# Three of 32 tiles of exponentials added up in DRAM by accumulating DMAs

**Profiler page.** One profiled execution on the slowest core, in us unless ns is written; L12 is line 12 of the kernel. 1 busy time (PEld: TensorE's weight loads), 2 busy tenths in 40 slices (PEclk: granted clock), 3 DMA queues, 4 the chain that ended last, 5 costly groups with the idle time before them and its releaser, 6 DMA issues. The chain is left out here.

```text
span 2060.9 us, 45892 instructions
## 1 busy us (share of the span) xinstructions
PE 1830.5 (89%) x17492; PEld 893.1 (43%) x17493; DVE 1520.8 (74%) x1587; ACT 1230.7 (60%) x1517; POOL 235.4 (11%) x217
## 2 busy tenths in 40 slices
PE   6885999999999999999999999741899999999963
PEld 3442233333333333333343333541666666666641
DVE  6665999999899998998999989699533333333334
ACT  2443999898998988989989989345112211111112
POOL 5001000000000000000000000026122222222221
PEclk9998999999999999999999999755699999999985
DMA  1222000000000000000000000380011111111126
GB/s 51 61 67 57 17 9 9 17 5 21 10 10 12 10 10 15 6 20 10 9 13 9 11 13 8 128 280 0 16 36 38 36 38 36 36 36 36 36 87 180
DMA packets 54849, 77.20 MB, mean 37 GB/s; under 512 B 9120, under 2 KB 39408, under 8 KB 54672
## 3 DMA queue, kind: packets, MB, share of 16 engines
q1 hardware_dynamic: 45120, 47.21, 7.7%
q0 software_dynamic: 9552, 27.54, 4.3%
HBM read 44.04 MB, written 17.69 MB: 30 GB/s over the span
## 5 line engine op out<-in xcount | busy, mean ns | idle before, releaser
L623 DVE TENSOR_TENSOR sums<-sums,Pb 128x2048 f32<-128x2048 f32 x432 | 989.4, 2290 | 58.9 <-ACT Pb L566 45.0
L566 ACT ACTIVATE Pb<-ps 128x1024 f32<-128x1024 f32 x1024 | 961.4, 1059 | 118.6 <-PE ps L443 104.9
L443 PE MATMUL ps<-Q,K 98*32 98x512 f16 x8216 | 542.1, 383 | 52.4 <-ACT Pb L566 34.6
L452 PE MATMUL ps<-Pb,V 128*32 128x512 f32 x4096 | 531.7, 595 | 0.0
L443 PEld LDWEIGHTS ps<-Q,K 98*32 98x32 f16 x8216 | 178.9, 96 | 543.4 <-ACT Pb L566 357.1
L1045 ACT ACTIVATE sg<-ps,unscale 128x512 f32<-128x512 f32 (+1 forms) x142 | 69.6, 541 | 411.8 <-PE ps L1000 411.8
L1000 PE MATMUL ps<-WX,xt 128*128 x1704 | 272.1, 309 | 3.9 <-issue 2.0
L1014 PE MATMUL ps<-W,hT 128*128 (+1 forms) x852 | 209.6, 388 | 0.9 <-ACT hT L1050 0.9
L1000 PEld LDWEIGHTS ps<-WX,xt 128*128 128x128 f16 x1704 | 147.0, 97 | 131.2 <-issue 29.3
L452 PEld LDWEIGHTS ps<-Pb,V 128*32 128x32 f32 x4096 | 123.9, 111 | 106.1 <-issue 1.4
L1014 PEld LDWEIGHTS ps<-W,hT 128*128 128x128 f32 (+1 forms) x852 | 150.3, 189 | 39.3 <-issue 24.7
(11 more groups left out here) (192 smaller groups left out, 1348.8 us busy)
## 6 DMA issues: line engine op xcount, KB each, us to landing
WX<-in_w SPq DMA_DIRECT2D x16, 682.0 KB, 11.5
Y<-expert_out POOLq DMA_DIRECT2D x16, 512.0 KB, 5.8
K<-kl SPq DMA_DIRECT2D x96, 64.0 KB, 2.0
Q<-X SPq DMA_DIRECT2D x192, 32.0 KB, 1.8
W<-in_w SPq DMA_DIRECT2D x8, 640.0 KB
xin<-in_x SPq DMA_DIRECT2D x8, 512.0 KB, 3.5
xres<-in_x SPq DMA_DIRECT2D x8, 512.0 KB, 3.5
normed<-XH SPq DMA_DIRECT2D x4, 1024.0 KB, 14.4
```

Source lines behind the costliest of these rows:

```text
L443: m = pe.matmul(ps[r * D:(r + 1) * D, score_banks(h) + b], K8[0:KR, f * HALF + j, t * P + r * D:t * P + (r + 1) * D], Q8[0:KR, f, j, :], s ...
L452: m = pe.matmul(ps[j * D:(j + 1) * D, bank(f)], V[:, t, (f * HALF + j) * D:(f * HALF + j + 1) * D], Pb[:, i % NP, j], start=t == 0, stop=t ...
L566: s.activation(Pb[:, i % NP, 2 * a:2 * a + 2], ps[:, at:at + 2], ACT.Exp).then_inc(expd, 1)
L623: v.tensor_tensor(sums[:, f], sums[:, f], Pb[:, i % NP], ALU.add).then_inc(v_sum, 1)
```

**Timings so far.**

| | before |
|---|---|
| time, median of 3 runs | 2062.78 us |
| profiled execution, time | 2062.7 us |
| its span in the profile | 2060.9 us |
| TensorE (PE) busy | 1830.5 us, 89% |
| VectorE (DVE) busy | 1520.8 us, 74% |
| ScalarE (ACT) busy | 1230.7 us, 60% |
| GpSimd (POOL) busy | 235.4 us, 11% |
| DMA, mean over the span | 37 GB/s |
| granted TensorE clock, mean | 0.936 of 2.4 GHz |

**Reference program.**

```python
q, k = _l2norm(q), _l2norm(k)                      # 4096 positions, 32 channels, 8 heads
attn = jnp.einsum('bhsd,bhtd->bhst', q, k) * temperature[None]
attn = jax.nn.softmax(attn, axis=-1)               # sums of exponentials over 4096 keys
out = jnp.einsum('bhst,bhtd->bhsd', attn, v)
```

**Modification.** In each half, three tiles (`DMA_TILES`) are no longer added by VectorE. GpSimd issues a DMA that stores the first of them to `tile_sums` in DRAM and two DMAs that add the others to it there; a fourth adds the result to VectorE's `sums` in SBUF. ScalarE waits for the DMA of such a tile before it writes that buffer of `Pb` again, and TensorE's totals wait for the fourth. Each of the four moves 1 MB and waits for the one before it. The later work of a half moves by three steps, and three of `PE_TILES` positions change per half, but not their number.

```diff
--- before.py
+++ after.py
@@ -40,6 +40,7 @@
     out_v = out.rearrange("a (k p) h w -> p (a k) (h w)", p=P)
     normed = nc.dram_tensor("normed", (S, C), F32, kind="Internal").ap()
     expert_out = nc.dram_tensor("expert_out", (NY, C), F32, kind="Internal").ap()
+    tile_sums = nc.dram_tensor("tile_sums", (2, P, HALF * W), F32, kind="Internal").ap()
     with ExitStack() as ctx:
         def sb(name, shape, dt, c=ctx):
             return c.enter_context(nc.sbuf_tensor(name, shape, dt))
@@ -67,7 +68,7 @@
             shh = sb("shh", [P, NH, 2], F16, ab)
             q_first = sem("q_first", ab)
             phase_a(nc, ab, sb, sem, ps, x_v, wqkv, wproj, temp, rw, ident, ones, sel, rwt, wpt, K8, V, QS, shh, Q8, X1, q_first)
-            phase_b(nc, sb, sem, ps, x_v, ident, ones, sel, wpt, K8, V, QS, Q8, X1, st, mv, q_first)
+            phase_b(nc, sb, sem, ps, tile_sums, x_v, ident, ones, sel, wpt, K8, V, QS, Q8, X1, st, mv, q_first)
         phase_c(nc, sb, sem, ps, ident, rwt, X1, st, mv, w1, w2, w3, normed, expert_out, out_v)
 
 
@@ -361,21 +362,27 @@
                 spread(NW - 1)
 
 
-def phase_b(nc, sb, sem, ps, x_v, ident, ones, sel, wpt, K8, V, QS, Q8, X1, st, mv, q_first):
+def phase_b(nc, sb, sem, ps, tile_sums, x_v, ident, ones, sel, wpt, K8, V, QS, Q8, X1, st, mv, q_first):
 
     STEPS = 2 * NT
     HALVES = 2 * STEPS
     NP = 4
-    AT_TAKE, AT_TOTAL, AT_ADD = 1, 3, 4
-    AT_DEN, AT_INVERT, AT_TURN, AT_NORM = 5, 6, 8, 8
-    AT_PROJ, AT_X1, AT_SUMS = (9, 12), (11, 14), 30
-
-    PE_TILES = ((16, 20, 24, 28), (10, 16, 22, 28))
+    AT_TAKE, AT_TOTAL, AT_ADD = 1, 6, 7
+    AT_DEN, AT_INVERT, AT_TURN, AT_NORM = 8, 9, 11, 11
+    AT_PROJ, AT_X1, AT_SUMS = (12, 15), (14, 17), 30
+
+    PE_TILES = ((19, 22, 25, 28), (14, 19, 24, 28))
+    DMA_TILES = ((4, 9, 14), (4, 9, 16))
+    ND = len(DMA_TILES[0])
     SETS = 3
 
     def summed(i):
 
-        return sum(k % NT not in PE_TILES[k // NT] for k in range(i))
+        return sum(k % NT not in PE_TILES[k // NT] + DMA_TILES[k // NT] for k in range(i))
+
+    def carried(i):
+
+        return sum(k % NT in DMA_TILES[k // NT] for k in range(i))
 
     VH = summed(NT)
 
@@ -392,6 +399,7 @@
         x_in, scored, expd, pv_done, v_sum, pesum_copied, totalled, den_added, den_ps, den_rec, att_copied, att_t, att_ready, proj_ps, x1_ready, stat = [
             sem(n, c) for n in ("xr_in", "scored", "expd", "pv_done", "v_sum", "pesum_copied", "totalled", "den_added", "den_ps", "den_rec", "att_copied", "att_t",
                                 "att_ready", "proj_ps", "x1_ready", "stat")]
+        dma_sum, sums_whole = sem("dma_sum", c), sem("sums_whole", c)
 
         def bank(f):
             return 6 + f
@@ -425,6 +433,33 @@
                 sp.wait_ge(scored, HALVES * (NW - 1) + 2 * NT)
                 load_q(NW - 1, 0)
                 sp.wait_ge(x_in, 16 * NW)
+
+            @block.gpsimd
+            def _(g):
+                def half(n, f, first=False):
+                    for k, t in enumerate(DMA_TILES[f]):
+                        i = f * NT + t
+                        if k == 0 and not (first and f == 0):
+
+                            g.wait_ge(sums_whole, 16 * (2 * n + f))
+                        if k:
+                            g.wait_ge(dma_sum, 16 * (2 * ND * n + ND * f + k))
+                        g.wait_ge(expd, n * HALVES + 2 * i + 2)
+                        from_pb = Pb[:, i % NP].rearrange("p j w -> p (j w)")
+                        if k:
+                            g.dma_start(tile_sums[f], from_pb, accum_op=ALU.add).then_inc(dma_sum, 16)
+                        else:
+                            g.dma_start(tile_sums[f], from_pb).then_inc(dma_sum, 16)
+                    g.wait_ge(dma_sum, 16 * (2 * ND * n + ND * (f + 1)))
+                    g.wait_ge(v_sum, (2 * n + f + 1) * VH)
+                    g.dma_start(sums[:, f].rearrange("p j w -> p (j w)"), tile_sums[f], accum_op=ALU.add).then_inc(sums_whole, 16)
+
+                half(0, 0, first=True)
+                half(0, 1)
+                for n in range(1, NW):
+                    half(n, 0)
+                    half(n, 1)
+                g.wait_ge(sums_whole, 16 * 2 * NW)
 
             @block.tensor
             def _(pe):
@@ -461,7 +496,7 @@
                     m.then_inc(pv_done, 1)
 
                 def total(n, f):
-                    pe.wait_ge(v_sum, (2 * n + f + 1) * VH)
+                    pe.wait_ge(sums_whole, 16 * (2 * n + f + 1))
                     pe.wait_ge(att_copied, 2 * n + f + 1)
                     for j in range(HALF):
                         m = pe.matmul(ps[j * D:(j + 1) * D, bank(f)], ones[:, 0:D], sums[:, f, j], start=True, stop=True)
@@ -558,7 +593,10 @@
                         if i >= NP or not first:
 
                             s.wait_ge(pv_done, n * STEPS + i - NP + 1)
-                            if (i - NP) % NT not in PE_TILES[(i - NP) % STEPS // NT]:
+                            of, ot = divmod((i - NP) % STEPS, NT)
+                            if ot in DMA_TILES[of]:
+                                s.wait_ge(dma_sum, 16 * (2 * ND * n + (carried(i - NP + 1) if i >= NP else carried(i - NP + 1 + STEPS) - 2 * ND)))
+                            elif ot not in PE_TILES[of]:
                                 s.wait_ge(v_sum, 2 * VH * n + (summed(i - NP + 1) if i >= NP else summed(i - NP + 1 + STEPS) - 2 * VH))
                         for a in range(2):
                             s.wait_ge(scored, n * HALVES + 2 * i + a + 1)
@@ -611,7 +649,7 @@
                                 invert(pn, pf)
                             if t == AT_NORM:
                                 normalise(pn, pf, first)
-                        if t in PE_TILES[f]:
+                        if t in PE_TILES[f] + DMA_TILES[f]:
                             continue
                         v.wait_ge(expd, n * HALVES + 2 * i + 2)
                         if t == 0:
```

**Forecast.** The prediction took TensorE to set the attention loop's pace, ScalarE just behind, with VectorE's late additions causing one stop per chunk. It summed 2063 - 18 + 77 = 2122 us, range 2044 to 2205 us.

**Outcome.** Change in run time: +2.9%.

The changed kernel takes 2123.06 us (median of four runs, 2118.04 to 2123.86), the kernel before 2061.93 us beside it: 1.0291 times as long, 95% interval 1.0273 to 1.0309, so 61 us slower.

A forecast was written before the change was run, and what follows sets the result against it.

The forecast's parts named there:

- main mechanism: Attention loop: an added 1 MB transfer must land before ScalarE may write the same buffer, four tiles later.
- a buffer that comes back too late: Attention loop: an adding transfer lands in 8.6 us, 2.4 us too late for ScalarE's return at 6.2 us.
- The estimate's step from plain to adding: Transfers of a half: an accumulating one must also read what it adds to, 3.4 us on top of 5.2 us.
- The count of stalls: Attention loop: two late adding transfers in each of 16 halves, 32 x 2.4 = 77 us lost.
- The gain: End of each of 8 chunks: relieving VectorE removes at most one 2.2 us stop, 18 us in all.
- The fourth transfer: Transfer into VectorE's sums: has about 10 us until the totals and costs nothing.
- the forgotten end: Last totals: no separate term; the fourth transfer, with about 10 us until the totals, was said to cost nothing.

**Why the total was right and three of its terms were wrong.**

The prediction was 2122 us against 2123.06 us measured. Its main mechanism held: ScalarE must wait for a DMA that still reads the buffer it wants to write, and without this wait 54 of the 61 us go away. That the sum met the time within 1 us is luck: three of its terms were wrong, and the errors cancel.

**The main cause: a buffer that comes back too late.** The prediction said that an adding 1 MB transfer lands in 8.6 us and a plain one in 5.2 us, where ScalarE is back at the buffer in about 6.2 us. Measured were 7.5 to 8.7 us, 4.1 us, and 5.6 us where TensorE makes no pause. The landing counts from the issue, which comes some 0.6 us after the exponential's end (743.2 and 743.85 us in the half shown): 0.6 + 8.7 - 5.6 = 3.7 us, where the stop is 3.85 us. With the three transfers of a half pointed at a buffer that nobody writes, and ScalarE's wait for them therefore gone, the kernel took 2068.81 us, though all the bytes still moved. With the two adding transfers of a half turned into plain stores, sources and waits kept, it took 2075.93 us. Adding alone is thus 2123.06 - 2075.93 = 47 us, 1.5 us for each of 32 transfers, and the wait for `Pb`, adding or not, 54 us. The estimate's step from plain to adding, one more read of 1 MB at the queue's rate, was 3.4 us; the trace has 3.4 to 4.6 us. The Trainium skill, "Collectives: The Full Stack", section "The bandwidth ceiling: the fold count and why AG ≠ RS ≠ AR", gives the same reason for a reduction's slowness: the add needs two source reads where a copy needs one. The added time here is in accord with it, the profile's byte counts don't show it (94.65 MB in the queue and 60.81 MB read from HBM, with adding and with plain stores alike), and no run here separates reading from adding.

**The count of stalls: 32 of 2.4 us said, 77 us in all.** The changed kernel's trace has 57.9 us of such waits in 27 stops, some of them behind the plain store. By chunk, the stops are 0.7, 1.9 and 3.9 us in the second half and 1.9 us in the first (678 to 822 us). The first half's second adding transfer costs ScalarE no stop of its own after the first chunk: the projection's matmuls fall into those steps, and ScalarE stands still there for TensorE anyway (2.6 us, before as after). The plain store's stop was not foreseen. It lands in 4.1 us, but in the second half it is issued some 2 us late, because it waits for the fourth transfer of the half before.

**The gain: 18 us said, 5 to 8 us measured.** This step failed. The prediction put a 2.2 us stop of ScalarE at the end of each of 8 chunks down to VectorE's backlog. With three tiles simply taken off VectorE and nothing else changed, the kernel took 2055.04 us against 2063.17 us, and with the moved steps as well 2057.98 us. A chunk still took 137.9 us after 138.0 us: within a chunk TensorE sets the pace.

The stop is not VectorE's. The tile behind it goes into the buffer of tile 28 of the half before, and TensorE sums that tile, so the code has ScalarE wait for no addition there. It stands only where the loop over the chunks begins anew: six times before (1.95 to 2.19 us), but not where the first chunk, written out in front of the loop, passes into it, nor in the middle of a chunk. ScalarE's timeline at that passage, before:

```profile
333.44 5.62 ACT L566 ACTIVATE Pb<-ps 128x1024 f32<-128x1024 f32 x6
```

Nor does VectorE's relief by itself decide its length: it is 1.98 to 2.21 us in the changed kernel and 1.96 to 2.36 us with plain stores, and 1.04 to 1.35 us in the three kernels in which ScalarE waits for a sum or a transfer at 25 tiles of a half and not at 28. What ScalarE does in that time no run here shows. The profile had named TensorE as the releaser; the prediction overruled it on the strength of one late VectorE addition, and that was wrong. VectorE's backlog did cost something, elsewhere: in the loop's first half, where ScalarE fell to VectorE's 2.39 us a tile (70.3 us, and 67.0 us with the three tiles left out), and at the end (2.5 us). In the changed kernel the stop is there too, though VectorE had just been waiting for ScalarE and its next addition ends only after ScalarE goes on; ScalarE's timeline of it, and VectorE's in front of it:

```profile
778.76 3.11 ACT L604 ACTIVATE Pb<-ps 128x1024 f32<-128x1024 f32 x3 [2.17 <-PE ps L487]
```

```profile
771.89 2.29 DVE L661 TENSOR_TENSOR sums<-sums,Pb 128x2048 f32<-128x2048 f32 x1 [0.88 <-ACT Pb L604]
774.39 4.62 DVE L661 TENSOR_TENSOR sums<-sums,Pb 128x2048 f32<-128x2048 f32 x2 [0.20 <-ACT Pb L604]
```

**The fourth transfer: nothing said, 11 us measured.** In the loop it has some 10 us and is nearly hidden. At the end there is no next half to hide it: the last totals wait 9.00 us for it where they waited 2.23 us for VectorE before. The kernel with all transfers but no wait for the buffer is 10.8 us above the one without transfers, and its loop only 1.4 us longer, so nearly all of this is the end: the wait there is 9.06 us and not 0.82 us, and the 52 matmuls behind it take 2.8 us more, at a granted clock of 0.62 after 0.88.

The sum, by medians: relief and moved steps -5.2, last transfer (and traffic) +10.8, waits for transfers at the plain store's speed +7.1, adding +47.1: +59.8 us. The changed kernel was 61.1 us above the runs of before beside it; the other 1.2 us are the difference between those and the runs of before beside the experiments. The prediction had -18 + 77 = +59: the overstated stalls (by 19 to 23 us) hid both the overstated gain (by 10 to 13) and the forgotten end (11). TensorE's busy time, up by 24 us though its instructions are the same in number, is not counted as a cost of its own, as it is contained in these terms: the granted clock between 250 and 1200 us goes from 1.00 to 0.98 (of 2.4 GHz) when TensorE stands still more often, and the kernels without the waits for adding transfers show 1829.1 to 1838.9 us again. How much of the 47 us goes by way of this clock is open.

Left open: whether a fifth buffer of `Pb`, which would give ScalarE one more tile of 1.9 us, would remove the stops; by these numbers some 2 us of the longest, 3.9 us, would stay (an estimate). It was not tried. Left open too are what the turn of the chunk loop costs ScalarE 1.0 to 2.4 us for, and whether an adding transfer's time goes to a second read.

**What to carry to other kernels.**

Before work is handed to a DMA, compare its landing time with the time in which the source buffer is wanted back: here 5.6 us against 4.1 us for a store and about 8 us for an accumulating one (and 0.6 us to the issue) decided 47 of the 61 us, and the mean load of the DMA engines, 0.30, said nothing. Relieving an engine (here VectorE) that runs behind in a stretch is worth only what the engine with the pace then wins over a whole period; compare periods, not single stops, and look in the code which engines a stop can wait for at all before you name one. Every chain of transfers that hides in the next round has a last round in which it does not.

**What the runs showed of the hardware.**

A software-queue transfer of 1 MB from SBUF to DRAM, 128 partitions of 8 KB, lands 4.1 us after its issue. The Trainium skill, "DMA: Bandwidth & Descriptors", section "Anatomy of one DMA — SWDGE (gpsimd) path", has about 2.0 us plus the bytes at 436 GB/s, which by my estimate is 4.4 us; the trace agrees within 0.3 us. With accumulation in DRAM it lands in 7.5 to 8.7 us (the longest seen are 9.3 us, in the first chunk, and 9.4 us, reading V), with accumulation in SBUF in 8.0 to 9.6 us. The queue's share of the 16 DMA engines shows the same: 18.8% of 2121.2 us with 48 adding transfers and 14.5% of 2072.7 us with 16 differ by 98 us, 3.1 us for each of the 32.

Sixty-four such transfers, 67 MB by the queue, beside a loop in which TensorE is busy 97% of the time lengthened it by 1.4 us in 1092, against the kernel that leaves them out. Between 250 and 1200 us TensorE was busy for 919.50 us before and for 920.21 us beside all the transfers with nobody waiting for their buffer; their load on the DMA engines rose from 0.04 to 0.33. Contention, which one might fear first, did not show in this loop. GpSimd needed 0.56 us for a plain issue and 0.86 us for an adding one.
